# GpSimd joins the tables of expert sums that VectorE added one by one; four PSUM banks for dense

## What was changed

GpSimd no longer adds table 1 to x. It adds part n of table 0 to part n of table 1, in the buffer of table 1, as the two arrive, and VectorE adds this joint part to x within dense (tiles 4 to 11). The loads of tables 0 and 1 alternate for that. For parts 4 to 7, GpSimd also adds tables 2 and 3 into the buffer of table 1. VectorE adds table 2's parts 0 to 3 in the slots of tiles 12 to 15, and behind dense table 3's parts 0 to 3 and then the joint parts 4 to 7. The outputs of dense rotate over four PSUM banks instead of two.

```diff
+PARTS = NT // PART
+JOINED = PARTS // 2
-B_OUT = (7, 3)
+B_OUT = (7, 3, 1, 0)
+NO = len(B_OUT)
...
@@ SyncE
-            for n in range(NT // PART):
+            for n in range(PARTS):
                 load_sum(sp, 0, n)
-            sp.wait_ge(a_ok, NT)
-            for n in range(NT // PART):
+                if n == PARTS // 2:
+                    sp.wait_ge(a_ok, NT)
                 load_sum(sp, 1, n)
             sp.wait_ge(scattered[1], 16 * chain.count(1))
-            for n in range(NT // PART):
+            for n in range(PARTS):
                 sp.wait_ge(dense_ok, TG * (n // 4) + TG)
                 load_sum(sp, 2, n)
-                sp.wait_ge(part_sum, n + 1)
+                sp.wait_ge(half_sum, n + 1)
                 load_sum(sp, 3, n)
@@ GpSimd
-            pool.wait_ge(part_sum, NT // PART)
-            for n in range(NT // PART):
-                part = slice(PART * n, PART * n + PART)
+            for n in range(PARTS):
+                pool.wait_ge(sum_in[0][n], 16)
                 pool.wait_ge(sum_in[1][n], 16)
-                pool.wait_ge(dadd_ok, PART * n + PART)
-                pool.tensor_tensor(x[:, part, :], x[:, part, :], sum_part(1, n), ALU.add).then_inc(half_sum, 1)
+                pool.tensor_tensor(sum_part(1, n), sum_part(0, n), sum_part(1, n), ALU.add).then_inc(half_sum, 1)
+            for n in range(JOINED, PARTS):
+                pool.wait_ge(sum_in[2][n], 16)
+                pool.wait_ge(sum_in[3][n], 16)
+                pool.wait_ge(part_sum, n + 1)
+                pool.tensor_tensor(sum_part(1, n), sum_part(2, n), sum_part(3, n), ALU.add).then_inc(joined_ok, 1)
@@ TensorE, and in add_dense of VectorE likewise
-                if t >= 2:
-                    pe.wait_ge(dadd_ok, t - 1)
+                if t >= NO:
+                    pe.wait_ge(dadd_ok, t - NO + 1)
-                    pe.matmul(ps[:, B_OUT[t % 2], 0:D], a, b, start=(m == 0), stop=False)
+                    pe.matmul(ps[:, B_OUT[t % NO], 0:D], a, b, start=(m == 0), stop=False)
@@ VectorE
             def add_first(n):
                 part = slice(PART * n, PART * n + PART)
-                dve.wait_ge(sum_in[0][n], 16)
+                dve.wait_ge(half_sum, n + 1)
                 dve.wait_ge(dadd_ok, n + LATER)
-                dve.tensor_tensor(x[:, part, :], x[:, part, :], sum_part(0, n), ALU.add).then_inc(part_sum, 1)
+                dve.tensor_tensor(x[:, part, :], x[:, part, :], sum_part(1, n), ALU.add).then_inc(part_sum, 1)
+
+            def add_second(n):
+                part = slice(PART * n, PART * n + PART)
+                if n < JOINED:
+                    dve.wait_ge(sum_in[2][n], 16)
+                else:
+                    dve.wait_ge(joined_ok, n - JOINED + 1)
+                dve.wait_ge(dadd_ok, min(NT, LATER + PARTS + n))
+                dve.wait_ge(part_sum, max(PARTS, n + 1))
+                ins = dve.tensor_tensor(x[:, part, :], x[:, part, :], sum_part(2 if n < JOINED else 1, n), ALU.add)
+                ins.then_inc(total_ok if n >= JOINED else second_sum, 1)
+
+            def add_last(n):
+                part = slice(PART * n, PART * n + PART)
+                dve.wait_ge(sum_in[3][n], 16)
+                dve.wait_ge(second_sum, n + 1)
+                dve.tensor_tensor(x[:, part, :], x[:, part, :], sum_part(3, n), ALU.add).then_inc(total_ok, 1)
 
             for t in range(NT):
                 q_low(t)
                 if t:
                     add_dense(t - 1)
-                if LATER <= t < LATER + NT // PART:
+                if LATER <= t < LATER + PARTS:
                     add_first(t - LATER)
+                elif t >= LATER + PARTS:
+                    add_second(t - LATER - PARTS)
             add_dense(NT - 1)
-
-            for n in range(NT // PART + 1):
-                if n < NT // PART:
-                    part = slice(PART * n, PART * n + PART)
-                    dve.wait_ge(sum_in[2][n], 16)
-                    dve.wait_ge(half_sum, n + 1)
-                    dve.tensor_tensor(x[:, part, :], x[:, part, :], sum_part(2, n), ALU.add).then_inc(part_sum, 1)
-                if n:
-                    part = slice(PART * (n - 1), PART * n)
-                    dve.wait_ge(sum_in[3][n - 1], 16)
-                    dve.wait_ge(part_sum, NT // PART + n)
-                    dve.tensor_tensor(x[:, part, :], x[:, part, :], sum_part(3, n - 1), ALU.add).then_inc(total_ok, 1)
+            for n in range(JOINED):
+                add_last(n)
+            for n in range(JOINED, PARTS):
+                add_second(n)
```

More of the change, by code:

```diff
@@ L347, in build @@
         half_sum = sem("half_sum")
+        joined_ok = sem("joined_ok")
         part_sum = sem("part_sum")
+        second_sum = sem("second_sum")
         total_ok = sem("total_ok")
@@ L923, in dense @@
                 for m, (a, b) in enumerate(mms):
-                    mm = pe.matmul(ps[:, B_OUT[t % 2], 0:D], a, b, start=False, stop=(m == len(mms) - 1))
+                    mm = pe.matmul(ps[:, B_OUT[t % NO], 0:D], a, b, start=False, stop=(m == len(mms) - 1))
                 mm.then_inc(dense_ok, 1)
@@ L1182, in add_dense @@
                     dve.wait_ge(part_sum, added)
-                dve.tensor_tensor(x[:, t, :], ps[:, B_OUT[t % 2], 0:D], x[:, t, :], ALU.add).then_inc(dadd_ok, 1)
+                dve.tensor_tensor(x[:, t, :], ps[:, B_OUT[t % NO], 0:D], x[:, t, :], ALU.add).then_inc(dadd_ok, 1)
             keys_values(0)
```

## The program it belongs to

```python
xn = layernorm(x)                                # 2048 tokens x 256
QKV = xn @ W_in.T + b_in
Q, K = rope(Q, 128), rope(K, 128)
A = sum(feature_map(K) * V, axis=-2)             # one row per sequence
attn = (A * Q) @ W_out.T + b_out + xn
routed[tok] += eo                                # 6 experts per token, scatter-add
shared = (silu(xn @ sg.T) * (xn @ su.T)) @ sd.T
out = x + attn + (routed + shared)
```

## The kernel as it stood

| | |
|---|---|
| time, median of 3 | 219.75 us |
| the profiled execution | 219.48 us, span 217.7 us |
| busy over the span | TensorE 184.8, VectorE 150.6, GpSimd 136.3, ScalarE 97.0 us |
| loads of the tables, first to last issue | 177.06 to 195.56 us |
| last add of a dense tile (line 1183) starts | 201.65 us |
| GpSimd's adds of table 1 (line 593) | 195.62 to 206.4 us |
| chain of waits behind dense | 13.3% of the last 43.7 us is line 1249, VectorE |
| stores (line 755), each from issue to landing | 2.3 us |

### Profiler output for the unedited kernel

How to read it: one execution, slowest core, us unless ns; L and a number is a source line. 1 busy time by engine, 2 the same in 40 slices (tenths; PEclk the granted TensorE clock), 3 DMA queues, 4 the chain that set the end, 5 groups by cost and what they waited for, 6 DMA issues and landing times. The chain is left out here.

```text
span 217.7 us, 4008 instructions
## 1 busy us (share of the span) xinstructions
PE 184.8 (85%) x1203; PEld 137.1 (63%) x1203; DVE 150.6 (69%) x452; ACT 97.0 (45%) x287; POOL 136.3 (63%) x125
## 2 busy tenths in 40 slices
PE   7999989369989989999899999998998399999000
PEld 7988879369755556555556565654564189999000
DVE  6867777999416467486657656958376875994994
ACT  2387588283534565355554435463537322222000
POOL 3369679864476778887768786788647740009900
PEclk9999999997999999999999999999999769999855
DMA  4999999996167899999998999899998459999255
GB/s 138 362 354 397 397 418 417 378 297 140 27 189 197 209 267 240 257 222 247 279 279 236 208 309 246 216 231 265 247 224 192 67 93 274 376 391 385 85 193 194
DMA packets 36733, 55.20 MB, mean 254 GB/s; under 512 B 5796, under 2 KB 28006, under 8 KB 36712
## 3 DMA queue, kind: packets, MB, share of 16 engines
q1 hardware_dynamic: 27328, 42.87, 59.1%
q0 software_dynamic: 6144, 9.44, 23.5%
q10 hardware_dynamic: 3240, 2.63, 3.7%
HBM read 37.36 MB, written 17.56 MB: 252 GB/s over the span
## 5 line engine op out<-in xcount | busy, mean ns | idle before, releaser
L586 POOL DMA_INDIRECT expert_sums<-eo,to_row x32 | 53.3, 1665 | 21.9 <-ACT eo L714 15.3
L954 PE MATMUL ps<-gu,gxT 128*64 128x192 f32 x256 | 27.9, 338 | 1.4 <-ACT gxT L692 1.1
L565 POOL DMA_INDIRECT gx<-token_rows,from_row x16 | 16.1, 1009 | 10.3 <-DVEq L1097 5.8
L769 PE MATMUL ps<-wT_hi,xT_lo 128*128 128x256 f32 (+1 forms) x64 | 22.2, 347 | 0.0
L769 PE MATMUL ps<-wT_hi,xT_hi 128*128 128x256 f32 (+1 forms) x64 | 22.1, 346 | 0.0
L769 PE MATMUL ps<-wT_lo,xT_hi 128*128 128x256 f32 (+1 forms) x64 | 22.1, 345 | 0.0
L987 PE MATMUL ps<-dn,hidT 96*64 96x256 f32 x128 | 21.3, 412 | 0.0
L954 PEld LDWEIGHTS ps<-gu,gxT 128*64 128x64 f32 x256 | 15.7, 136 | 7.9 <-issue 4.4
L714 ACT ACTIVATE eo<-ps 128x256 f32<-128x256 f32 x32 | 12.2, 382 | 18.0 <-PE ps L987 18.0
L769 PE MATMUL ps<-bias_hl,ones 128*128 128x256 f32 (+1 forms) x32 | 13.6, 424 | 6.9 <-ACT q L604 5.3
L610 ACT ACTIVATE v<-ps 128x256 f32<-128x256 f32 x16 | 6.1, 384 | 24.8 <-PE ps L769 24.8
(11 more groups left out here) (183 smaller groups left out, 518.4 us busy)
## 6 DMA issues: line engine op xcount, KB each, us to landing
gu<-_L_ffn_gate_up_proj_dram SPq DMA_DIRECT2D x64, 192.0 KB, 4.3
expert_sums<-zeros SPq DMA_DIRECT2D x10, 640.0 KB, 8.3
dn<-in_L_ffn_down_proj_dram SPq DMA_DIRECT2D x32, 192.0 KB, 4.3
x<-in_L_attn_X_dram SPq DMA_DIRECT2D x4, 512.0 KB, 6.0
token_rows<-q SPq DMA_DIRECT2D x4, 512.0 KB, 7.0
expert_sums<-q SPq DMA_DIRECT2D x4, 512.0 KB, 7.6
wT_hi<-expert_sums SPq DMA_DIRECT2D x8, 256.0 KB, 6.6
wT_lo<-expert_sums SPq DMA_DIRECT2D x8, 256.0 KB, 7.9
```

What stands on the lines that cost most here:

```text
L565: pool.indirect_dma_start(gx_row[i % GX], None, rows[:, :], bass.IndirectOffsetOnAxis(ap=from_row[:, i:i + 1], axis=0)).then_inc(gx_in[i % ...
L586: pool.indirect_dma_start(sums[:, :], bass.IndirectOffsetOnAxis(ap=to_row[:, i:i + 1], axis=0), eo[:, i % 4, :], None, compute_op=ALU.add) ...
L769: mm = pe.matmul(o, a, b, start=(m == 0), stop=(m == len(mms) - 1))
L954: mm = pe.matmul(ps[CAP * e:CAP * e + CAP, B_H, 0:2 * I], gxT[:, i % 2, kd, CAP * e:CAP * e + CAP], gu[:, i % NW, e, kd, :], start=(kd == ...
```

## On the chip

Change in run time: -1.6%.

The kernel with the change took 216.47 us, the median of 4 runs (216.06 to 216.93), beside 219.75 us for the kernel before. The ratio is 0.9844, with a 95% interval of 0.9801 to 0.9886, so it is faster by 1.6%.

The account below looks back on a forecast made before the run. VectorE alone was taken to bound the kernel behind dense, while TensorE is full within dense. 7.8 us saved less 5 us lost made it 3 us faster: 216.8 us, range 213.2 to 219.8.

Parts of the forecast that it names:

- 7.8 us saved behind dense: Behind dense: 8 of VectorE's 16 adds go, the other 8 cost about 0.6 us each; tail about 5 us instead of 12.8.
- 5 us lost in dense: Within dense: VectorE's adds that meet GpSimd's joins get longer and slow TensorE's pace; 7 times about 0.7 us, some 5 us.
- the slow first adds: Behind dense, kernel before: the first of VectorE's 16 adds slowed by GpSimd, 1.67 us in the mean against 0.69 alone.
- the joins end before dense does: End of dense: GpSimd's joins should finish before dense, and the last load land near 202 us, so neither adds time.
- The 0.7: Within dense: extra time in us for each of 7 VectorE adds expected to meet a join of GpSimd.
- The four banks: Within dense: longer adds go into TensorE's pace, four banks or not, because dense waits for VectorE's low part.
- The side on which it could have ended: Within dense: 12 adds each take 1.67 us, VectorE waits for joins, dense ends over 10 us later; 221.5 us; slower 0.13.

## Looking back

### Why the prediction was right, and where a term of it was off

The prediction was 216.8 us, and 216.47 us was measured. Its sum was 7.8 us saved behind dense less 5 us lost in dense. From the two traces it was 7.19 us saved behind dense (13.17 to 5.98 us, from the last dense add's start to the last add's end), 2.80 us lost in dense (22.56 to 25.36), 0.69 us lost in the stores (2.88 to 3.57), and a first dense add 0.10 us later: 3.60 us, the difference of the spans, 217.7 and 214.1.

**The main cause of the gain: VectorE makes 8 adds behind dense instead of 16, and behind dense it had been the only thing that the end waited for.** It was forecast so. With GpSimd's adds out of both kernels, the 16 adds took 10.04 us in the one before and the 8 took 5.23 us in the one after, so the 8 adds less are worth 4.81 us, 0.6 us each. With table 2's four adds put back behind dense the adds took 2.75 us longer and dense 1.33 us less, 1.35 us in sum, and the kernel took 218.01 us instead of 216.47.

**The other part of the 7.19 us isn't fewer adds.** The kernel before also lost time behind dense to GpSimd's late adds of table 1: with these left out, its 16 adds took 10.04 us instead of 13.17, 3.13 us less. The changed kernel loses 0.75 us there (5.98 against 5.23 us without the joins). The prediction named the slow first adds, but listed only the 8 adds removed as what is saved; at 0.6 us each they are 4.8 of its 7.8 us, and the other 3 us came in because it took the tail before with the slow adds and the tail after without. It also said that the joins end before dense does. They did not: the last one ended at 205.77 us, 1.2 us behind the start of the last dense add, and the first add there met it; that is the 0.6 us by which the 7.8 was too high.

**The term that was mis-sized: what GpSimd's joins cost in dense.** Forecast were 7 adds at 0.7 us more each, 5 us; measured were 2.80 us, and without the joins dense took 22.51 us, as before. The 0.7 was given no reason: the slow adds before took 1.67 us and an add alone 0.69, which makes 0.98, and 7 times that is 6.9 us. More adds than forecast met a join, 9 of 12, but all save one were stretched by 0.23 to 0.41 us. The starts of the single instructions show why. An add with both inputs in SBUF that starts while GpSimd runs such an operation lasts until about 0.56 us after that operation ends, and GpSimd's next one, 1.29 us alone, then takes 1.7. In the kernel before, adds of VectorE followed each other without a gap, so each began 0.1 to 0.5 us behind the start of one of GpSimd's and sat out most of it (3.34 us for two). Within dense 0.77 us of work with an input in PSUM lie between two adds (from 191.32 to 192.09 us), which GpSimd doesn't disturb; so the next add began only 0.38 us ahead of the end of a join (at 190.38, the join ending at 190.76) and took 0.94 us. From then on the two engines were in step: a tile took 1.69 to 1.71 us instead of 1.52, and the joins started 1.70 to 1.71 us apart. That cost about 0.2 us a tile. Half of the loss in dense lies elsewhere, at the one add of 1.77 us: it began 0.08 us behind the start of a join, VectorE had waited 0.46 us for the join before, and that tile took 2.89 us, 1.37 more than 1.52. Where the first adds meet a join isn't settled by the plan and differs from one execution to another: with two banks the first one took 1.01 us and the same stretch of 7 tiles 12.00 us instead of 12.92, while an add of table 2 took 1.79 us later on. The Trainium skill says in "SBUF — State Buffer", section "Who interferes with whom", that a VectorE instruction with two SBUF inputs contends with a GpSimd instruction that reads SBUF, and that one with at most one SBUF input, outside the 2-port modes, does not. These traces agree: 0.69 us grew to 0.94 and 1.77 us for the adds with two SBUF inputs, and the dense adds beside the same joins stayed at 0.41 us.

**The four banks** were forecast to make no difference, since dense waits for VectorE's low part. With two banks dense took 25.18 us, with four 25.36, and neither trace has a wait of TensorE for a dense add.

**The stores** were left out of the sum. Parts that come 0.6 us apart put the stores closer together, and each landed 2.9 us behind its issue instead of 2.3; that cost 0.69 us. The 16 DMA engines were busy all the time then (share 1.04 to 1.06 from 208 to 212 us, 0.68 and 0.58 before). In all five traces with parts 0.6 us apart the span ends 3.50 to 3.74 us behind the last add, in both with parts 1.2 us apart 2.84 to 2.88. So the forecast came close since its misses partly cancel: the saving was 0.6 us too high and the stores' 0.7 us were missing, the cost in dense was 2.2 us too high.

**The side on which it could have ended**, joins so slow that VectorE waits for them, showed once, for 0.46 us: the second part of table 1 had landed late, and its join, which met an add, took 1.80 us. The price named for it, 221.5 us, doesn't follow from its terms: over 10 us more in dense less the 7.8 saved is 222 us or more.

Taken together, what GpSimd costs VectorE was not saved but moved: 3.13 us behind dense before, 2.85 us in dense and 0.75 us behind it after. Left open is how much the joins of tables 2 and 3 alone are worth: without them the profiled execution was 1.13 us longer by its stretches, and the median (216.36 us) was not above that of the change.

### What to carry to other kernels

Work that a helper engine takes over is worth counting twice: what leaves the engine at the end of the chain (here 0.6 us an add), and what the helper then costs that engine wherever they run beside each other (here 3.6 us for 12 joins), also on the side of before, where the same cost may lie already. Price such a meeting by the pattern of the stretch, not by a mean from another one: an add in an unbroken row of adds was held up by 1.0 us, the same add with 0.77 us of PSUM work between two of them by 0.25 us, save where one began just behind the start of a join (1.08 us). When the last producers speed up, look at the stores behind them: here they kept the DMA engines busy without a gap and each took 0.6 us longer.

### What was not expected of the hardware

That the two engines fall into step. In all four kernels in which GpSimd joins tables 0 and 1, VectorE's adds settled at 0.92 to 0.94 us by the third one, whatever the slowest one ahead of that had taken (1.77 us with the change, 1.01 with two banks, 1.41 with table 2 behind dense, 1.76 with tables 2 and 3 not joined), and went back to 0.69 us as soon as the joins ended.
